# The last row tile without gathers: match-and-replace marks its four entries and TensorE multiplies them with g

## The chip, the core and the metric

The kernel runs on one core of one Trainium2 chip. The metric is device time in microseconds of one execution, the median of several. A core has TensorE (PE, matrix products into PSUM), VectorE (DVE), ScalarE (ACT), GpSimd (POOL) and the DMA queues, of which SyncE's (SP) and GpSimd's are used here. Each engine works through its own list of instructions in order; they wait for one another through semaphores.

## The reference

x is 1354 nodes with 64 features, adj a 1354 x 1354 matrix, stored dense, most of whose entries are zero, with a diagonal that is never zero. Everything is f32.

```python
h = jnp.maximum(_layernorm(x, axis=-1), 0.0)
S = _laplacian(adj)            # A * dinv[:, None] * dinv[None, :]
S = _poly(S, theta)            # I + S * t0 + S @ S * t1, t = sigmoid(theta)
S = _laplacian(S)
rank = jnp.argsort(jnp.argsort(-S, axis=-1), axis=-1)
S = S * jnp.where(rank < 4, 1.0, 0.0)
out = x + (S @ h) @ W.T + b
```

So each row of the final matrix keeps its four largest entries, and an output row is x + b plus four weighted rows of g = h @ W.T.

## The kernel before

**Tiles.** The 1354 rows are cut into ten tiles of 128 rows and a last one of 74 (`FULL` = 10, `LAST` = 74, `r = FULL` is the last row tile). The product S @ S is made row tile by row tile: `multiply` at L1029 accumulates a tile into one of two PSUM tensors `U[0]` and `U[1]` (tile m uses `U[m % 2]`), in three column chunks `CH` of 512, 512 and 330, each with three passes (high and low parts, L939) over 11 blocks of the contraction. The last row tile is the loop at L1061, which signals each finished chunk with `tail_chunk`.

**Ahead of the products.** g is computed once in the middle of tile 2 (`multiply_h`, L1021), copied to `h` and stored to DRAM as `g_scratch` by GpSimd (L391, L392). adj is staged in `row_stage` (two slots, tile m in slot m % 2), turned on VectorE (L674) and, for its mixed last blocks, on TensorE into the PSUM tensor `T` (`transpose_mixed`, L921). SP loads the stages in order; the last one is that of tile 10, in slot 0 (L338 to L341), issued by 168.87 us.

**Ranking a full tile.** ScalarE copies the product from `U` to one of six slots of `prod` (L519). `rank(r)` at L833 is VectorE's part: scale the columns into `V` (L838), add the diagonal (L841), take the eight largest (L844), scale four of them to weights (L849), search their positions (L851). GpSimd gathers the four rows of g per partition with four indirect DMAs (L407, two sets of buffers), and two tiles later VectorE adds the four terms to `y_out` (`add_terms`, L823). VectorE's order is written out by hand at L866 to L880.

**The last row tile.** From L883 on it is ranked straight from PSUM: a product per chunk (L886), the additions of tiles 8 and 9 between them, the maximum of the first two chunks (L892), the diagonal (L895), the maximum of the last chunk (L898), the maximum of both (L900), the search (L902), the weights (L903). Then GpSimd gathers four times (L417) and VectorE adds four times (L906). SP stores the ten full tiles when their terms are added (L344) and the last tile when its four terms are (L346); L347 waits for both stores.

TensorE's and ScalarE's lists end earlier: TensorE's with the last chunk, ScalarE's with the copy of tile 9's product at L578.

Of the kernel before, what the change touches and what calls it, by code (L numbers as in the profile page):

```python
# [33 lines left out]
def poly_graph_kernel(nc, x, adj, theta, W, b, out):  # L34
    f32, f32r, u32 = mybir.dt.float32, mybir.dt.float32r, mybir.dt.uint32
    ALU, ACT, AX = mybir.AluOpType, mybir.ActivationFunctionType, mybir.AxisListType

    P = 128
    N, F = x.shape
    FULL = N // P  # L40
    NT = FULL + 1
    LAST = N - FULL * P
# [8 lines left out]
    MAIN = FULL * P  # L51
    KEEP = 4
    EPS = 1e-5
    CUT16 = CUT // 16 * 16
    CH = [(c, min(c + 512, N)) for c in range(0, N, 512)]
    BLK = [range(c, min(c + 4, NB)) for c in range(0, NB, 4)]
# [15 lines left out]
    with ctx:  # L72
        def sb(name, shape, dt=f32):
            return ctx.enter_context(nc.sbuf_tensor(name, shape, dt))

        def sem(name):
            return ctx.enter_context(nc.semaphore(name))
# [10 lines left out]

        prod = sb("prod", [P, XR, N])
        stream = [prod[:, i, :] for i in (4, 3, 5)]  # L90
        V = sb("V", [P, N])
        vec_bc = sb("vec_bc", [P, N])
        y_out = sb("y_out", [P, NT, F])
        h = sb("h", [P, NT, F])
# [30 lines left out]
        WT_sb = b_bc[0:F, :]  # L125
        xc = prod[:, 2, 0:NT * F].rearrange("p (k f) -> p k f", f=F)
        LT2 = V[:, 0:MAIN]
        head_LT = LT[:, 0:8 * P].rearrange("p (a m q) -> p a m q", m=2, q=P)

# [4 lines left out]

        U = [ctx.enter_context(nc.psum_tensor(f"U{i}", [P, 3 * 512], f32)) for i in range(2)]
        T = ctx.enter_context(nc.psum_tensor("T", [P, 2, 512], f32))
        hT_ps = U[1][0:F, 0:N]
        WT_ps = U[1][0:F, 3 * 512 - F:3 * 512]
        g_ps = U[1][:, 0:NT * F].rearrange("p (k f) -> p k f", f=F)  # L140
# [33 lines left out]
            sem("slot_freed"), sem("V_ready"), sem("top_ready"), sem("index_ready"), sem("weight_ready"))  # L174
        gather_begun, term_added = sem("gather_begun"), sem("term_added")
        gather_in = [[sem(f"gather_in{i}_{j}") for j in range(KEEP)] for i in range(2)]
        out_stored = sem("out_stored")

# [13 lines left out]
            return min(k, MIX) + 1  # L193

        slots = [prod[:, i, :] for i in (4, 3, 5, 0, 1)] + [V[:, :]]
        MV1 = NB - HEAD
        loads = [(k, n % (RING + 2)) for n, k in enumerate(range(HEAD, NB))]
        loads += [(0, 0), (1, 1), (2, 2), (3, 5), (4, 0), (5, 1), (6, 2)]
# [49 lines left out]
        def _(sp):  # L249
# [88 lines left out]
            for m in range(LATE + 1, NT):  # L338
                sp.wait_ge(late_stage_in, stage_count(m - 1))
                sp.wait_ge(T_made, T_count(m - 2))  # L340
                load_stage(m, late_stage_in)  # L341

            sp.wait_ge(term_added, KEEP * FULL)
            sp.dma_start(full_tiles(out), y_out[:, 0:FULL, :]).then_inc(out_stored, 16)  # L344
            sp.wait_ge(term_added, KEEP * NT)
            sp.dma_start(out[FULL * P:N, :], y_out[0:LAST, FULL, :]).then_inc(out_stored, 16)  # L346
            sp.wait_ge(out_stored, 32)  # L347

        @block.gpsimd
        def _(pool):  # L350

            nc.gpsimd.memset(y_out[:, FULL, :], 0.0).then_inc(x_padded, 1)
            nc.gpsimd.memset(ident[:, :], 0.0).then_inc(ident_zero, 1)
            pool.wait_ge(ident_zero, 1)
            nc.gpsimd.affine_select(out=ident[:, :], in_=ident[:, :], compare_op=ALU.not_equal, fill=1.0,
                                    base=0, pattern=[[-1, P]], channel_multiplier=1).then_inc(ident_ready, 1)

            nc.gpsimd.memset(low_of_L[:, :], 0.0).then_inc(mix_step, 1)
            nc.gpsimd.memset(sign_of_A[:, :], 1.0).then_inc(mix_step, 1)
            nc.gpsimd.memset(low_of_A[:, :], 1.0).then_inc(mix_step, 1)  # L360
            pool.wait_ge(mix_step, 3)

            masks = [(low_of_L[:, 0:1], -1.0, LAST, -1), (low_of_L[:, 1:2], -1.0, CUT - LAST + 1, 1),
                     (sign_of_A[:, :], -1.0, LAST, -1), (low_of_A[:, :], 0.0, CUT - LAST + 1, 1)]
            for mask, fill, base, step in masks:
                nc.gpsimd.affine_select(out=mask, in_=mask, compare_op=ALU.is_gt, fill=fill, base=base,
                                        pattern=[[0, 1]], channel_multiplier=step).then_inc(masks_ready, 1)

            for m in range(HEAD):
                pool.wait_ge(stage_in[m], stage_count(m))  # L370
                nc.gpsimd.tensor_copy(row_stage[:, m, N:NS].rearrange("p (a q) -> p a q", a=2),
                                      row_stage[:, m, MAIN:N].unsqueeze(1).to_broadcast([P, 2, LAST])
                                      ).then_inc(head_again, 1)

            pool.wait_ge(x_in, 32)
            mean_bc = mean[:, :].unsqueeze(2).to_broadcast([P, NT, F])
            rstd_bc = rstd[:, :].unsqueeze(2).to_broadcast([P, NT, F])
            pool.wait_ge(ln_mean, 1)
            nc.gpsimd.tensor_tensor(xc, y_out[:, :, :], mean_bc, ALU.subtract).then_inc(ln_step, 1)
            pool.wait_ge(ln_step, 1)  # L380
            nc.gpsimd.tensor_tensor(h[:, :, :], xc, xc, ALU.mult).then_inc(ln_centered, 1)
            nc.gpsimd.tensor_scalar(xc, xc, 0.0, None, ALU.max).then_inc(ln_step, 1)
            pool.wait_ge(small_in, 32)
            nc.gpsimd.tensor_tensor(y_out[:, :, :], y_out[:, :, :],
                                    b_bc[:, :].unsqueeze(1).to_broadcast([P, NT, F]), ALU.add).then_inc(xb_ready, 1)
            pool.wait_ge(ln_step, 2)
            pool.wait_ge(ln_rstd, 1)
            nc.gpsimd.tensor_tensor(h[:, :, :], xc, rstd_bc, ALU.mult).then_inc(h_ready, 1)

            pool.wait_ge(g_copied, 1)  # L390
            pool.dma_start(full_tiles(g_dram), h[:, 0:FULL, :]).then_inc(g_stored, 16)  # L391
            pool.dma_start(g_dram[FULL * P:N, :], h[0:LAST, FULL, :]).then_inc(g_stored, 16)  # L392
            pool.wait_ge(g_stored, 32)

            nc.gpsimd.memset(mix_ident, 0.0).then_inc(mix_step, 1)
            for i, (block, shift) in enumerate([(0, 0), (0, -LAST), (1, CUT), (1, CUT - LAST)]):
                pool.wait_ge(mix_step, 4 + i)
                half = mix_ident[:, block * P:(block + 1) * P]
                nc.gpsimd.affine_select(out=half, in_=half, compare_op=ALU.not_equal, fill=1.0, base=shift,  # L400
                                        pattern=[[-1, P]], channel_multiplier=1).then_inc(mix_step, 1)
            pool.wait_ge(mix_step, 8)
            pool.sem_inc(mix_ident_ready, 1)

            def gather(q, nr):
                for j in range(KEEP):
                    nc.gpsimd.indirect_dma_start(  # L407
                        gathered[q][0:nr, j, :], None, g_dram[:, :],
                        bass.IndirectOffsetOnAxis(ap=index[0:nr, q, j:j + 1], axis=0)).then_inc(gather_in[q][j], 16)

            with pool.Fori(0, FULL // 2) as pair:
                for q in range(2):
                    pool.wait_ge(index_ready, 2 * pair + (q + 1))
                    pool.sem_inc(gather_begun, 1)
                    gather(q, P)
            pool.wait_ge(index_ready, NT)
            gather(FULL % 2, LAST)  # L417

        @block.scalar
        def _(act):  # L420
# [96 lines left out]
            def copy_product(m, p, slot):  # L517
                act.wait_ge(U_done, m + 1)
                nc.scalar.activation(prod_flat[:, bass.ds(slot * N, N)],  # L519
                                     U[p][:, 0:N], ACT.Copy).then_inc(U_copied, 1)  # L520
# [55 lines left out]
                step(2 * pair + 1, 1)  # L576
            act.wait_ge(slot_freed, FULL - (XR - 1))
            copy_product(FULL - 1, 1, (FULL - 1) % XR)  # L578

        @block.vector  # L580
        def _(dve):
# [18 lines left out]
            v.memset(zv[:, :], 0.0)  # L600
            v.memset(LT[:, NT * P:NP], 0.0)
            v.memset(vec_cols, 0.0)
            v.memset(deg[:, :], 1.0).then_inc(cleared, 1)

# [217 lines left out]
            def add_terms(r):  # L823

                nr, q = rows(r), r % 2
                for j in range(KEEP):
                    dve.wait_ge(gather_in[q][j], 16 * (r // 2 + 1))
                    if j:
                        dve.wait_ge(term_added, KEEP * r + j)
                    v.scalar_tensor_tensor(y_out[0:nr, r, :], gathered[q][0:nr, j, :], weight[0:nr, q, j:j + 1],  # L830
                                           y_out[0:nr, r, :], ALU.mult, ALU.add).then_inc(term_added, 1)
# [52 lines left out]
            for n, (c0, c1) in enumerate(CH):  # L884
# [5 lines left out]
                if n == 1:  # L890
# [8 lines left out]
            dve.wait_ge(top_ready, r + 2)  # L899
            v.max(top[0:LAST, :], top2[0:LAST, :]).then_inc(top_ready, 1)  # L900
            dve.wait_ge(top_ready, r + 3)
            v.max_index(index[0:LAST, r % 2, :], top[0:LAST, :], V[0:LAST, 0:N]).then_inc(index_ready, 1)  # L902
            v.tensor_scalar(weight[0:LAST, r % 2, :], top[0:LAST, 0:KEEP], c_col[0:LAST, r:r + 1], None,  # L903
                            ALU.mult).then_inc(weight_ready, 1)
            dve.wait_ge(weight_ready, r + 1)
            add_terms(r)  # L906

        @block.tensor
        def _(pe):
# [151 lines left out]
            for c0, c1 in CH:  # L1061
                for k in range(NT):
                    ins = three_passes(m % 2, k, c0, c1, LAST)
                ins.then_inc(tail_chunk, 1)

_INS = ["x", "adj", "L0_gnn_theta", "L0_gnn_W", "L0_gnn_b"]

# [17 lines left out]
```

## Time and profile before

| | us |
|---|---|
| median of 3 runs | 258.61 |
| lowest, highest | 257.24, 259.15 |
| time of the profiled execution | 259.46 |
| its span, first to last instruction | 257.2 |
| mean granted TensorE clock in it | 0.981 |

The profile is of one execution. Its span is shorter than its time by 2.3 us, which lies outside the instructions. In the rows further down times are microseconds from the span's start, unless marked ns; PEld is TensorE's weight load, which overlaps its matmuls; a line such as L902 is a line of the kernel before. "[1.39 <-DMA ...]" behind an instruction is the time its engine sat idle ahead of it, and what ended that. A matmul of f32 operands (not f32r) appears as two instructions. The clock column gives the granted share of TensorE's full clock, 1.00 being 2.4 GHz and 0.50 being 1.2 GHz.

### The profile page before, as it was taken

What the parts mean: (1) busy time and instruction counts of PE and PEld (TensorE: products, weight loads), DVE (VectorE), ACT (ScalarE), POOL (GpSimd) and SP (SyncE); (2) the same over time, 40 slices, a digit from 0 to 9 for tenths busy, and PEclk for the clock granted to TensorE, in tenths of its full rate; (3) what the DMA queues carried; (4) which work ended last, traced back from release to release, by engine and by line L of the source; (5) the groups of instructions that cost most, each with busy time, mean ns of one, the idle gap of its engine ahead of it and who ended that gap; (6) DMA issues with size and microseconds to landing.
All of it is one profiled execution on the core that took longest, in us unless ns stands there. A gap on an engine that the chain in (4) does not pass through costs nothing. (4 is left out here: it accounts for less than half of the span.)

```text
span 257.2 us, 3247 instructions
## 1 busy us (share of the span) xinstructions
PE 233.3 (91%) x1158; PEld 194.7 (76%) x1158; DVE 187.1 (73%) x305; ACT 89.7 (35%) x190; POOL 66.2 (26%) x72
## 2 busy tenths in 40 slices
PE   5889999979997999998999999999999999999700
PEld 5668888868895889887789888888888988866600
DVE  0695979979549699648797996997987967093631
ACT  3686793485411840202512512431252530200000
POOL 2000007500020400000038336526606071505052
PEclk9999999999999999999999999999999999999975
DMA  6977806532997129970841221121000000000100
GB/s 203 422 273 244 184 8 177 147 108 76 325 326 192 20 95 277 307 229 2 219 108 26 73 54 22 31 48 20 20 0 22 0 15 5 20 3 15 56 6 11
DMA packets 13310, 28.23 MB, mean 110 GB/s; under 512 B 4283, under 2 KB 8698, under 8 KB 13298
## 3 DMA queue, kind: packets, MB, share of 16 engines
q1 hardware_dynamic: 11650, 26.34, 34.0%
q0 software_dynamic: 1648, 1.74, 3.3%
q8 instruction: 6, 0.10, 0.2%
q14 instruction: 6, 0.05, 0.1%
HBM read 27.36 MB, written 0.71 MB: 109 GB/s over the span
## 5 line engine op out<-in xcount | busy, mean ns | idle before, releaser
L949 PE MATMUL U<-A_hi,L_lo 128*128 128x512 f32 (+3 forms) x321 | 119.4, 372 | 5.0 <-ACT prod L519 1.4
L950 PE MATMUL U<-A_lo,L_hi 128*128 128x512 f32 (+3 forms) x321 | 118.0, 368 | 0.0
L951 PE MATMUL U<-A_hi,L_hi 128*128 128x512 f32 (+3 forms) x321 | 117.9, 367 | 0.0
L949 PEld LDWEIGHTS U<-A_hi,L_lo 128*128 128x128 f32 (+1 forms) x321 | 59.2, 184 | 16.2 <-ACT prod L519 1.7
L951 PEld LDWEIGHTS U<-A_hi,L_hi 128*128 128x128 f32 (+1 forms) x321 | 59.0, 184 | 10.5
L950 PEld LDWEIGHTS U<-A_lo,L_hi 128*128 128x128 f32 (+1 forms) x321 | 59.1, 184 | 10.0
L407 POOL DMA_INDIRECT scrap<-g_scratch,scrap x24 | 27.0, 1125 | 88.3 <-DVE scrap L851 73.5
L452 ACT ACTIVATE LT<-LT,s 128x128 f32<-128x128 f32 x80 | 24.3, 389 | 39.0 <-DVE LT L674 39.0
L407 POOL DMA_INDIRECT h<-g_scratch,scrap x20 | 24.4, 1218 | 26.1 <-DVE scrap L851 21.2
L773 DVE CUSTOM_DVE_ANT_0 prod<-prod,vec_bc 128x1354 f32<-128x1354 f32 (+1 forms) x15 | 24.7, 1646 | 8.4 <-DMA prod<-in_adj_dram 7.3
L511 ACT ACTIVATE L_hi<-LT 128x1536 fp32r<-128x1536 f32 x8 | 11.9, 1487 | 33.1 <-DVE LT L723 32.2
L838 DVE TENSOR_TENSOR V<-prod,vec_bc 128x1354 f32<-128x1354 f32 x10 | 15.5, 1546 | 9.3 <-ACT prod L519 7.5
L519 ACT ACTIVATE prod<-U 128x1354 f32<-128x1354 f32 (+1 forms) x10 | 12.9, 1286 | 24.0 <-PE U L945 16.7
L674 DVE STREAM_TRANSPOSE LT<-row_stage 128x1280 f32<-128x1280 f32 x8 | 20.5, 2568 | 0.3
L743 DVE TENSOR_TENSOR L_lo<-LT,L_hi 128x1280 fp32r<-128x1280 f32 x8 | 11.9, 1486 | 10.0 <-ACT L_hi L511 10.0
L844 DVE MAX8 scrap<-V 128x8 f32<-128x1354 f32 x10 | 15.7, 1572 | 0.3
L851 DVE FIND_INDEX8 scrap<-scrap,V 128x8 uint32<-128x1354 f32 x10 | 15.6, 1561 | 0.0
L830 DVE SCALAR_TENSOR_TENSOR y_out<-scrap,y_out 128x64 f32<-128x64 f32 (+1 forms) x24 | 6.8, 283 | 9.2 <-DMA scrap<-g_scratch,scrap 7.7
L625 DVE TENSOR_TENSOR A_lo<-prod,A_hi 128x1354 fp32r<-128x1354 f32 x8 | 12.5, 1560 | 0.0
L945 PE MATMUL U<-A_lo,L_hi 94*128 94x512 f32 (+3 forms) x33 | 12.2, 369 | 0.0
L944 PE MATMUL U<-A_hi,L_hi 128*128 128x512 f32 (+3 forms) x33 | 12.2, 369 | 0.0
L434 ACT ACTIVATE A_hi<-prod 128x1354 fp32r<-128x1354 f32 x8 | 10.6, 1325 | 3.5 <-PE T L918 3.5
(136 smaller groups left out, 178.1 us busy)
## 6 DMA issues: line engine op xcount, KB each, us to landing
prod<-in_adj_dram SPq DMA_DIRECT2D x19, 677.0 KB, 6.4
row_stage<-in_adj_dram SPq DMA_DIRECT2D x32, 160.0 KB, 6.3
vec_bc<-vec_scratch SPq DMA_DIRECT2D x3, 677.0 KB, 4.2
row_stage<-in_adj_dram SPq DMA_DIRECT2D x2, 677.0 KB, 4.9
V<-in_adj_dram SPq DMA_DIRECT2D x2, 677.0 KB
prod<-in_adj_dram SPq DMA_DIRECT2D x2, 338.5 KB
scrap<-g_scratch,scrap POOLq DMA_INDIRECT x24, 2.5
V<-in_adj_dram SPq DMA_DIRECT2D x1, 338.5 KB
```

Source lines behind the costliest of these rows:

```text
L407: nc.gpsimd.indirect_dma_start(gathered[q][0:nr, j, :], None, g_dram[:, :], bass.IndirectOffsetOnAxis(ap=index[0:nr, q, j:j + 1], axis=0)) ...
L452: ins = nc.scalar.activation(block, block, ACT.Copy, scale=s[:, k:k + 1])
L519: nc.scalar.activation(prod_flat[:, bass.ds(slot * N, N)], U[p][:, 0:N], ACT.Copy).then_inc(U_copied, 1)
L625: v.tensor_tensor(A_lo[:, k, :], source(k), A_hi[:, k, :].bitcast(f32), ALU.subtract).then_inc(lo_ready, 1)
L674: v.transpose(main[:, 0:MAIN].rearrange("p (k b j) -> p b k j", b=GROUPS, j=G), row_stage_flat[:, bass.ds(p * NS, MAIN)].rearrange("p (b i ...
L773: v.tensor_tensor_reduce(out=scrap[0:rows(k), 0:N] if n == 0 and load in KEPT else tile, in0=tile, in1=vec_bc[0:rows(k), 0:N], scale=1.0, ...
L838: v.tensor_tensor(V[:, 0:N], prod[:, r % XR, :], vec_bc[:, 0:N], ALU.mult).then_inc(slot_freed, 1)
L844: v.max(top[:, :], V[:, 0:N]).then_inc(top_ready, 1)
L851: v.max_index(index[:, q, :], top[:, :], V[:, 0:N]).then_inc(index_ready, 1)
L949: mm.matmul(o, lo, A_hi[:, k, c0:c1], start=(k == 0), stop=False)
L950: mm.matmul(o, hi, A_lo[:, k, c0:c1], start=False, stop=False)
L951: return mm.matmul(o, hi, A_hi[:, k, c0:c1], start=False, stop=False)
```

## The change

Ahead of the last row tile, SP loads g in node order (block k of 128 nodes on 128 partitions) into slot 1 of `row_stage`, which tile 9 has left. After the eight largest are known, four of them are overwritten with a value that no entry has, and match-and-replace writes a copy of `V` in which the four largest are that value. The fifth to eighth needle match four pad columns behind `V`. A comparison and a multiplication per chunk then leave in `V` the four chosen entries and zeros. TensorE turns the 11 blocks of `V` (74 rows, up to 128 columns each) into PSUM, ScalarE copies them to SBUF, and TensorE multiplies them with g, accumulating over the 11 blocks. VectorE scales the result by `c_col` and adds it to `y_out` in one step. The search, the weights, the four gathers and the four additions of this tile are gone; the ten full tiles are as before.

```diff
+    ABSENT = -3.0e38
...
-        V = sb("V", [P, N])
+        V = sb("V", [P, N + KEEP])
...
+        g_nodes = row_stage[:, 1, 0:NT * F].rearrange("p (k f) -> p k f", f=F)
+        replaced = prod_flat[0:LAST, 4 * N:5 * N + KEEP]
+        chosen_T = LT[:, 0:NT * LAST]
...
+        chosen_ps = [T[:, 0, 0:4 * LAST], T[:, 1, 0:4 * LAST], U[1][:, 0:4 * LAST]]
+        last_ps = U[1][0:LAST, 512:512 + F]
...
 (SP)
+            sp.wait_ge(g_stored, 32)
+            sp.wait_ge(T_made, T_count(FULL - 1))
+            sp.dma_start(g_nodes[:, 0:FULL, :], g_dram[0:MAIN, :].rearrange("(k p) f -> p k f", p=P)).then_inc(g_loaded, 16)
+            sp.dma_start(g_nodes[0:LAST, FULL, :], g_dram[MAIN:N, :]).then_inc(g_loaded, 16)
             sp.wait_ge(term_added, KEEP * FULL)
             sp.dma_start(full_tiles(out), y_out[:, 0:FULL, :]).then_inc(out_stored, 16)
-            sp.wait_ge(term_added, KEEP * NT)
+            sp.wait_ge(last_added, 1)
...
 (GpSimd)
-            pool.wait_ge(index_ready, NT)
-            gather(FULL % 2, LAST)
...
 (ScalarE)
+            act.wait_ge(Llo_ready, FULL - 2 + NC)
+            for c, cols in enumerate(BLK):
+                act.wait_ge(chosen_turned, c + 1)
+                k0, width = cols[0], min(4, NT - cols[0]) * LAST
+                nc.scalar.activation(chosen_T[:, k0 * LAST:k0 * LAST + width], chosen_ps[c][:, 0:width],
+                                     ACT.Copy).then_inc(chosen_copied, 1)
...
 (VectorE, its start)
+            v.memset(V[:, N:N + KEEP], ABSENT)
...
 (VectorE, its end)
-            v.max_index(index[0:LAST, r % 2, :], top[0:LAST, :], V[0:LAST, 0:N]).then_inc(index_ready, 1)
-            v.tensor_scalar(weight[0:LAST, r % 2, :], top[0:LAST, 0:KEEP], c_col[0:LAST, r:r + 1], None,
-                            ALU.mult).then_inc(weight_ready, 1)
-            dve.wait_ge(weight_ready, r + 1)
-            add_terms(r)
+            v.memset(top[0:LAST, KEEP:8], ABSENT).then_inc(top_ready, 1)
+            dve.wait_ge(top_ready, r + 4)
+            v.match_replace(replaced, top[0:LAST, :], V[0:LAST, 0:N + KEEP], ABSENT).then_inc(V_ready, 1)
+            dve.wait_ge(V_ready, r + 2)
+            for c0, c1 in CH:
+                v.scalar_tensor_tensor(V[0:LAST, c0:c1], replaced[:, c0:c1], ABSENT, V[0:LAST, c0:c1],
+                                       ALU.is_equal, ALU.mult).then_inc(chosen, 1)
+            dve.wait_ge(last_summed, 1)
+            v.scalar_tensor_tensor(y_out[0:LAST, r, :], last_ps, c_col[0:LAST, r:r + 1], y_out[0:LAST, r, :],
+                                   ALU.mult, ALU.add).then_inc(last_added, 1)
...
 (TensorE, its end)
+            def turn_chosen(c):
+                pe.wait_ge(chosen, c + 1)
+                for k in BLK[c]:
+                    if k < NT:
+                        at = (k - BLK[c][0]) * LAST
+                        ins = mm.transpose(chosen_ps[c][0:rows(k), at:at + LAST], V[0:LAST, k * P:k * P + rows(k)],
+                                           ident[0:LAST, 0:LAST])
+                ins.then_inc(chosen_turned, 1)
+
+            def multiply_chosen(c):
+                pe.wait_ge(chosen_copied, c + 1)
+                for k in BLK[c]:
+                    if k < NT:
+                        ins = mm.matmul(last_ps, chosen_T[0:rows(k), k * LAST:(k + 1) * LAST], g_nodes[0:rows(k), k, :],
+                                        start=(k == 0), stop=(k == NT - 1))
+                return ins
+
+            pe.wait_ge(U_copied, FULL)
+            turn_chosen(0)
+            turn_chosen(1)
+            pe.wait_ge(g_loaded, 32)
+            multiply_chosen(0)
+            turn_chosen(2)
+            multiply_chosen(1)
+            multiply_chosen(2).then_inc(last_summed, 1)
```

## Rows read from the trace of the kernel before

**Rows 1.** The page, busy time of each engine, its share of the span and instructions.

```profile
...
PE 233.3 (91%) x1158; PEld 194.7 (76%) x1158; DVE 187.1 (73%) x305; ACT 89.7 (35%) x190; POOL 66.2 (26%) x72
...
```

**Rows 2.** The chain of waits, 236 to 258 us: start, length, what.

```profile
...
251.52 3.34 DMA scrap<-g_scratch,scrap
...
```

**Rows 3.** The timeline, 242.5 to 258 us: start, length, instruction, what ended the idle time.

```profile
...
242.67 0.31 PE L945 MATMUL U<-A_lo,L_hi 94*74 94x330 f32 x1
...
244.41 0.17 DVE L900 MAX8 scrap<-scrap 74x8 f32<-74x16 f32 x1
244.62 0.09 DVE L902 MATCH_VALUE_LOAD scrap<-scrap,V 74x8 f32 x1
244.70 1.56 DVE L902 FIND_INDEX8 scrap<-scrap,V 74x8 uint32<-74x1354 f32 x1
246.18 0.21 DVE L903 TENSOR_SCALAR scrap<-scrap,c_col 74x4 f32<-74x4 f32 x1
246.56 1.37 POOL L407 DMA_INDIRECT scrap<-g_scratch,scrap  x1 [9.28 <-DVE scrap L902]
...
255.19 0.25 SPq L346 DMA_DIRECT2D out_dram<-y_out  x1
```

**Rows 4.** Windows: busy time of each engine, granted clock, DMA share, GB/s.

```profile
...
246.50:247.20 0.70, 0.00 (x0) 0.00 (x0) 0.00 (x0) 0.00 (x0) 0.64 (x1) 1.00 0.00 0
247.30:257.20 9.90, 0.00 (x0) 0.00 (x0) 1.12 (x4) 0.00 (x0) 4.64 (x4) 0.50 0.08 10
...
```

**Rows 5.** VectorE's groups by shape: busy us, mean ns, idle before.

```profile
...
L674 DVE STREAM_TRANSPOSE LT<-row_stage 128x1280 f32<-128x1280 f32 x8 | 20.5, 2568 | 0.3
...
L838 DVE TENSOR_TENSOR V<-prod,vec_bc 128x1354 f32<-128x1354 f32 x10 | 15.5, 1546 | 9.3 <-ACT prod L519 7.5 <-issue 1.6
...
L629 DVE SCALAR_TENSOR_TENSOR A_lo<-prod,low_of_A,A_lo 94x1354 fp32r<-94x1354 f32 x1 | 1.6, 1618 | 0.0
L656 DVE SCALAR_TENSOR_TENSOR L_hi<-LT,low_of_L,L_hi 128x256 fp32r<-128x256 f32 x1 | 1.6, 1577 | 0.0
...
L902 DVE FIND_INDEX8 scrap<-scrap,V 74x8 uint32<-74x1354 f32 x1 | 1.6, 1558 | 0.0
...
L730 DVE SCALAR_TENSOR_TENSOR LT<-h,t,LT 128x256 f32<-128x256 f32 x1 | 0.5, 488 | 0.9 <-ACT LT L492 0.9
...
L603 DVE MEMSET deg<- 128x12 f32 x1 | 0.1, 68 | 0.0
```

**Rows 6.** TensorE's timeline, five stretches of it.

```profile
...
2.28 1.49 PE L957 MATMUL U<-ident 128*128 128x128 f32 x6
...
3.13 1.49 PE L957 MATMUL U<-ident 128*128 128x128 f32 x6
...
6.21 1.06 PE L957 MATMUL U<-ident 128*128 128x128 f32 x8
...
62.06 1.32 PE L1017 MATMUL U<-ident,h 128*64 128x128 f32 x11
...
71.34 2.58 PE L1025 MATMUL U<-b_bc,prod 64*128 64x64 f32 x22
...
```

**Rows 7.** ScalarE's groups by shape.

```profile
...
L440 ACT ACTIVATE LT<-T,s 128x256 f32<-128x256 f32 x10 | 4.6, 460 | 0.5 <-DVE s L641 0.5
...
L492 ACT ACTIVATE LT<-T,s 128x128 f32<-128x128 f32 x9 | 3.2, 352 | 0.7 <-PE T L923 0.7
...
```

**Rows 8.** The timeline around the last two turns of adj, 184 to 215 us.

```profile
...
185.33 0.43 PE L923 MATMUL T<-ident,row_stage 128*128 128x128 f32 x2 [0.24 <-DVE row_stage L677]
...
196.79 0.94 POOL L407 DMA_INDIRECT scrap<-g_scratch,scrap  x1 [0.30 <-issue]
...
214.18 1.44 DVE L830 SCALAR_TENSOR_TENSOR y_out<-scrap,y_out 128x64 f32<-128x64 f32 x4
...
```

**Rows 9.** DMA issues: transfer, queue, count, KB each, median us to landing.

```profile
...
scrap<-g_scratch,scrap POOLq DMA_INDIRECT x24, 2.5
...
g_scratch<-h POOLq DMA_DIRECT2D x1, 320.0 KB, 7.0
...
```

More of the change, by code:

```diff
@@ L176, in poly_graph_kernel @@
         gather_in = [[sem(f"gather_in{i}_{j}") for j in range(KEEP)] for i in range(2)]
+        g_loaded, chosen, chosen_turned, chosen_copied, last_summed, last_added = (
+            sem("g_loaded"), sem("chosen"), sem("chosen_turned"), sem("chosen_copied"), sem("last_summed"),
+            sem("last_added"))
         out_stored = sem("out_stored")
@@ L193, in lo_count @@
             return min(k, MIX) + 1
-        slots = [prod[:, i, :] for i in (4, 3, 5, 0, 1)] + [V[:, :]]
+        slots = [prod[:, i, :] for i in (4, 3, 5, 0, 1)] + [V[:, 0:N]]
         MV1 = NB - HEAD
```

## The prediction

> **What bounds the kernel now.** I read the page's busy shares first and the end of the chain of waits second. TensorE fills 91% of the span [rows 1], but the chain that ended last finishes in something else: from 251.52 on it is the fourth of four indirect gathers and its landing, 3.34 us [rows 2]. The timeline of the last 15 us shows the order [rows 3]: the last matmul starts at 242.67 and ends at 242.98, four short VectorE steps run to 244.58 (244.41 + 0.17), the index search ends at 246.26, the first of the four gathers starts on GpSimd at 246.56, the others follow 1.65 us apart ((251.52 - 246.56) / 3), and each addition starts when its rows have landed. The store is issued at 255.19 and the span ends at 257.2 [rows 4], so 2.0 us stand behind the issue. The stretch the change rewrites is 244.58 to 255.19, 10.61 us. TensorE and ScalarE do nothing in it.
>
> **What goes.** The search (1.56 us), the weights, the gathers and the landing waits, all on the path: the 10.61 us above. GpSimd's last work is then the fourth gather of tile 9, which ends at 237.28 (246.56 less the 9.28 idle ahead of it [rows 3]), behind the cover of the matmuls.
>
> **What comes, on VectorE.** Durations are those of [rows 5]. The small memset is 0.07, started 0.04 after its wait (the needle load starts at 244.62, when the maximum it waits for has ended at 244.58 [rows 3]; I use 0.04 for every handover, between engines too). Needle load: 0.08 ahead of the pass, as 244.62 to 244.70. Match-and-replace doesn't occur in the trace. Lower bound 1.56, the index search over the same row; upper bound 2.7, the 2.57 us of the transposing pass over 1280 elements scaled to 1358. I take 1.56: the search (one input, hardly an output) and the product (two inputs, a full output) both take 1.55 to 1.56 for 1354 elements, and this is another plain pass. It ends at 244.58 + 0.04 + 0.07 + 0.04 + 0.08 + 1.56 = 246.37.
>
> The three select-and-multiply pieces are scalar_tensor_tensor. That form takes 0.488 for 256 and 1.618 for 1354 elements, 1.03 ns each above 0.22: 0.75 for 512 and 0.57 for 330. Without a wait between two VectorE steps the second starts 0.08 before the first ends (246.18 against 246.26 [rows 3]). From 246.41 the pieces end at 247.16, 247.83 and 248.32.
>
> **What comes, on TensorE and ScalarE.** The new work is 11 turns (4, 4, 3), three PSUM copies and 11 multiplications, and an f32 multiplication is two matmul instructions (22 for 11 at L1025). TensorE takes them in written order: turn 0, turn 1, multiply 0, turn 2, multiply 1, multiply 2. The prices depend on the clock. At full clock eight 128x128 take 1.06 us, (1.06 - 0.28) / 7 = 0.112 apart; 22 with 64 moving columns take 2.58, still 0.112 apart (bound by 128 stationary columns); 11 turns take 1.32, 0.11 apart [rows 6]. The weights of the final multiplications are 74 columns wide: 0.112 x 74/128 = 0.065 each, an estimate. Right after the kernel's start, TensorE having done nothing before, the same 128x128 come in sixes of 1.49 us, and those seen from 2.28 and from 3.13 lie four instructions apart: 0.85 / 4 = 0.213 each, twice the time; one then lasts 1.49 - 5 x 0.213 = 0.42. I take these as the times at the lower of the two levels, 1.2 GHz, and use them as the price of half clock: 0.21 a turn, 0.13 a narrow matmul, 0.42 from start to end of the last of a burst. The first of a burst after a pause has 0.1 to 0.2 more.
>
> Copies on ScalarE from PSUM: 0.352 for 128, 0.460 for 256 elements [rows 7], 0.84 ns each; 296 elements give 0.49, 222 give 0.43.
>
> **The sum at half clock.** Turn 0 starts 247.20, ends 248.41; copy 0 ends 248.94. Turn 1 keeps TensorE to 249.05; multiply 0 (8 x 0.13) to 250.10; turn 2 to 250.64, done 250.85, its copy done 251.32, hidden behind multiply 1 (to 251.69); multiply 2's last ends 252.68. One addition from PSUM, 0.28, to 253.00; store issued 253.03. That is 255.19 - 253.03 = 2.16 us saved. **At full clock** the same walk: turn 0 done 247.91, copy 0 248.44, multiply 0 to 249.03, turn 2 done 249.50 and its copy 249.97 (now on the path), last matmul 250.60, store issued 250.95: 4.24 us saved.
>
> **Which clock.** The granted clock stands at 1.00 until 247.2 and at 0.50 from 247.3 on [rows 4]: it fell to the lower level 4.3 us after the last matmul ended, with TensorE idle. The first turn starts at 247.2, the same moment, 4.2 us into the same idle stretch. One profile doesn't show how that moment moves between executions. If it falls as late as the first multiplication, 249, turns 0 and 1 are cheap and about 2.9 is saved; so the half-clock case spans 2.1 to 2.9 and I take 2.4. The new work comes in short bursts with waits between them, far less than the unbroken matmuls under which the clock stood at 1.00, so I lean to the fall. The Trainium skill ("TensorE: Matmul & The Clock Gate", Part 4) adds a rule against this change: transposes do not count as TensorE being busy in the way matmuls do, so the turns would not hold the clock. By that rule the sum is the half-clock one, without it 4.2. No row of before shows turns alone against an idle engine.
>
> **What moves at no cost.** The load of g (347 KB, two SP issues) is put behind SP's last stage load and waits for the turn at 185.33 [rows 8]; SP then issues nothing else until the store of the full tiles. The store of g, 320 KB, landed in 7.0 us [rows 9], so g is there by about 193, 56 us early; if it weren't, TensorE would stop after turn 1. It can slow the gathers of tiles 6 and 7. Tile 6's last gather is issued by 197.7 (196.79 + 0.94) and its additions come at 214.18 [rows 8]: over 16 us, of which an undisturbed landing takes 2.5 [rows 9]. The copies stand last on ScalarE, which has been idle since tile 9's product. The pad's memset at the start lies beside the loads of the first tiles, which everything waits for; without that cover it would be 0.07. GpSimd's queue only loses work; the stores keep their order.
>
> **The base.** The profiled execution took 259.46 for a span of 257.2; the median of three runs is 258.61, 0.85 below it. I subtract savings from the median. A measurement of this kernel can tell about 1% (2.6 us) from no change.
>
> **The rivals.**
> (A, forecast, 0.57) The end chain runs mostly at half clock: 258.61 - 2.4 = 256.2, own range 255.7 to 256.6.
> (B, 0.33) The clock stays up through the turns, or falls only at their end: 258.61 - 4.2 = 254.4. For it: the clock held for 4.3 us of complete idleness [rows 4], and here work arrives before that. Against it: the fall came 0.06 us after the planned start.
> (C, 0.05) Match-and-replace costs 2 ns an element, 2.7 us: 1.1 less is saved in either case, 257.3 at half clock. For it, the transposing pass; against it, the search and the product at 1.15 ns.
> (D, slower, 0.04) VectorE's three select pieces are stretched. One scalar_tensor_tensor of 128x256 took 1.577 us where the same size took 0.488 [rows 5], 3.2 times, at a time when GpSimd was computing. At that factor the three pieces cost (0.75 + 0.75 + 0.57) x 2.2 = 4.6 more, giving 258.61 - 2.4 + 4.6 = 260.8. It decides for "slower than before" once they lose more than 2.4. Against it: GpSimd is idle after 237.3 in the new kernel.
> (E, 0.01) The ending isn't set by this path (GpSimd's closing work, say): 258.6.
>
> **How the numbers follow.** Predicted 256.1, A with a little room for the late fall. Low end 254.0, B with 0.4 more; high end 257.6, C at half clock with 0.3. Outside lie D, E and the edges: under 0.2. Faster by over 1% (below 256.0) takes nearly all of B (0.32) and of A the third in which the clock falls late or the base is drawn high (0.18): 0.50. Within 1%: the rest of A, C and E, 0.45. Slower: D, and a little of base drift, 0.05.
>
> **What would show it.** Match-and-replace at 1.56; pieces ending near 247.2, 247.8, 248.3; the first turn near 247.2; the granted clock of the windows around it; spacing of the turns 0.11 or 0.21 and of the last matmuls 0.065 or 0.13; the store issued at 251.0 or 253.0 (if the matmuls end at 242.98), 2.03 before the end. The prediction is wrong if TensorE waits for g, if a copy's handover is far above 0.04, or if anything before 244.58 moves.

## The result

Median 256.57 us over 14 runs (255.34 to 258.08), against 258.99 over 14 runs of the kernel before. The ratio is 0.9908 with a 95% interval of 0.9879 to 0.9937, a gain of 2.4 us. Timed again on another occasion (e10 below) it was 0.9894 (0.9826 to 0.9963). The profiled execution has a span of 254.6 us against 257.2 in the profile before.

The page's busy line of the changed kernel, which answers to [rows 1]:

```profile
...
PE 240.5 (94%) x1191; PEld 202.6 (80%) x1191; DVE 188.1 (74%) x306; ACT 91.0 (36%) x193; POOL 58.1 (23%) x68
...
```

TensorE is busier (233.3 to 240.5 us) and GpSimd less busy (66.2 to 58.1): the end of the kernel has moved from one to the other. The tail's share is 4.64 us more on TensorE (the window of 246.1 to 252.6 below) and 5.4 less on GpSimd (four gathers of 1.33 to 1.37); the rest of both differences lies ahead of the tail. The timeline of the end, which answers to [rows 3] (start, length, instruction, and in brackets the engine's idle time ahead of it and what ended that). L920 is the small memset, L922 match-and-replace, L925 the three select pieces, L1094 the turns, L594 the copies, L1102 the multiplications, L928 the addition, L359 the last store:

```profile
...
242.94 0.31 PE L968 MATMUL U<-A_lo,L_hi 94*74 94x330 f32 x1
...
244.68 0.17 DVE L918 MAX8 scrap<-scrap 74x8 f32<-74x16 f32 x1
244.92 0.06 DVE L920 MEMSET scrap<- 74x4 f32 x1
245.02 0.09 DVE L922 MATCH_VALUE_LOAD prod<-scrap,V 74x8 f32 x1
245.10 1.55 DVE L922 MATCH_REPLACE8 prod<-scrap,V 74x1358 f32<-74x1358 f32 x1
246.68 1.70 DVE L925 SCALAR_TENSOR_TENSOR V<-prod,V 74x512 f32<-74x512 f32 x3
...
247.52 1.26 PE L1094 MATMUL T<-ident,V 74*128 74x74 f32 x8 [4.27 <-DVE V L925]
248.34 0.90 ACT L594 ACTIVATE LT<-T 128x296 f32<-128x296 f32 x2 [23.30 <-PE T L1094]
...
248.90 1.24 PE L1102 MATMUL U<-row_stage,LT 128*74 128x64 f32 x8
...
249.94 0.58 PE L1094 MATMUL U<-ident,V 74*128 74x74 f32 x3
...
250.31 1.96 PE L1102 MATMUL U<-row_stage,LT 128*74 128x64 f32 x14
...
252.31 0.28 DVE L928 SCALAR_TENSOR_TENSOR y_out<-U,c_col,y_out 74x64 f32<-74x64 f32 x1 [3.93 <-PE U L1102]
252.62 0.24 SPq L359 DMA_DIRECT2D out_dram<-y_out  x1
```

The last product starts at 242.94 and, lasting 0.31, ends at 243.25, and the last store is issued at 252.62, 9.37 us later. Before, it was 255.19 - 242.98 = 12.21 us. So 2.84 us are gone from the tail; the last product itself ends 0.27 us later in this profile than in the one before. The rest behind the issue is as before, 2.0 us. I use this stretch, from the end of the last product to the issue of the last store, as the yardstick of all that follows: in the profiles taken, the last product ends anywhere from 241.6 to 246.4 for reasons that lie ahead of the change, and that scatter is larger than most effects looked for here. The stretch itself comes back to 0.02 us where the tail is the same: 12.20 in e8, 9.36 in e10, and 7.63 in both e1 and e5. The profiled executions of e1 and e9 are slow ones, over 1.5% above the fastest run of the same kernel; of them only the tail is read.

The windows on either side of the clock's fall, which answer to [rows 4]; the third figure from the right is the granted share of the clock:

```profile
...
243.30:245.90 2.60, 0.00 (x0) 0.00 (x0) 2.40 (x7) 0.00 (x0) 0.00 (x0) 1.00 0.08 29
246.10:252.60 6.50, 4.64 (x33) 4.28 (x33) 2.53 (x5) 1.19 (x3) 0.00 (x0) 0.50 0.00 0
...
```

The clock stood at 1.00 until 245.9 and at 0.50 from 246.1 on: it fell 2.8 us after the last product ended, with TensorE idle, and 1.5 us before the first turn. The whole tail on TensorE runs at 1.2 GHz. The chain of waits (start, length, what) shows what the tail is made of now, in place of the gathers of [rows 2]:

```profile
...
245.02 1.64 DVE prod L922 x2
...
247.52 1.26 PE T L1094 x8
...
248.90 1.24 PE U L1102 x8
...
250.52 1.77 PE U L1102 x14
...
```

No DMA and no GpSimd is left in it. Between these pieces lie 0.14 us before the turns and 0.12 before the first multiplications (the gaps from 247.38 to 247.52 and from 248.78 to 248.90).

### The profile page after: what moved, and what is told of

It reads as the page before. It is cut to its first block and busy times, and to the rows that moved or that the text cites. A ratio compares the mean times of both kernels' runs of the same rounds, so it can differ in the third digit from the quotient of the medians.

```text
span 254.6 us, 3315 instructions
## 1 busy us (share of the span) xinstructions
PE 240.5 (94%) x1191; PEld 202.6 (80%) x1191; DVE 188.1 (74%) x306; ACT 91.0 (36%) x193; POOL 58.1 (23%) x68
## 5 line engine op out<-in xcount | busy, mean ns | idle before, releaser
L972 PEld LDWEIGHTS U<-A_hi,L_lo 128*128 128x128 f32 (+1 forms) x321 | 59.8, 186 | 15.1 <-ACT prod L530 1.8
L974 PEld LDWEIGHTS U<-A_hi,L_hi 128*128 128x128 f32 (+1 forms) x321 | 59.6, 186 | 10.6
L973 PEld LDWEIGHTS U<-A_lo,L_hi 128*128 128x128 f32 (+1 forms) x321 | 59.7, 186 | 10.0
L420 POOL DMA_INDIRECT scrap<-g_scratch,scrap x20 | 22.5, 1123 | 81.6 <-DVE scrap L869 77.0
L463 ACT ACTIVATE LT<-LT,s 128x128 f32<-128x128 f32 x80 | 24.3, 389 | 36.4 <-DVE LT L692 36.4
L420 POOL DMA_INDIRECT h<-g_scratch,scrap x20 | 22.6, 1131 | 25.0 <-DVE scrap L869 20.1
L530 ACT ACTIVATE prod<-U 128x1354 f32<-128x1354 f32 (+1 forms) x10 | 12.9, 1286 | 24.3 <-PE U L968 17.1
L594 ACT ACTIVATE LT<-T 128x296 f32<-128x296 f32 x2 | 0.8, 417 | 23.4 <-PE T L1094 23.3
```

The lines of the kernel that those rows point to most:

```text
L420: nc.gpsimd.indirect_dma_start(gathered[q][0:nr, j, :], None, g_dram[:, :], bass.IndirectOffsetOnAxis(ap=index[0:nr, q, j:j + 1], axis=0)) ...
L463: ins = nc.scalar.activation(block, block, ACT.Copy, scale=s[:, k:k + 1])
L972: mm.matmul(o, lo, A_hi[:, k, c0:c1], start=(k == 0), stop=False)
L973: mm.matmul(o, hi, A_lo[:, k, c0:c1], start=False, stop=False)
L974: return mm.matmul(o, hi, A_hi[:, k, c0:c1], start=False, stop=False)
```

## The experiments

e2, e3, e5, e6 and e7 ran once each (254.61, 258.95, 254.61, 261.06 and 254.58 us, beside medians of the kernel before of 259.26 for e2 and e3 and 259.20 for the others). One execution scatters by more than the effects looked for (the kernel before took 257.24 to 261.92), so of these only the stretch and the rows of the tail are read. e1, e4 and e10 ran four times, e9 six times and e8 ten times; where a ratio to the kernel before is given, the kernel before ran beside them.

### e7: three of the four gathers taken out of the kernel before

```diff
-            gather(FULL % 2, LAST)
+            nc.gpsimd.indirect_dma_start(gathered[0][0:LAST, 0, :], None, g_dram[:, :], ...)   # entry 0 alone
...
-            add_terms(r)
+            # one scalar_tensor_tensor, entry 0 alone
```

SP's wait ahead of the last store is for one term instead of four.

> The kernel before, with one of the last tile's four gathers and additions (three of its four terms are left out). If the gathers stand one behind another on the path, as the prediction says, the stretch from the last product to the store's issue falls by three times 1.65, from 12.2 to 7.3. If the landing of the first gather takes most of it, it falls by less than 3.

The timeline of its end:

```profile
...
243.00 0.31 PE L949 MATMUL U<-A_lo,L_hi 94*74 94x330 f32 x1
...
246.90 1.37 POOL L417 DMA_INDIRECT scrap<-g_scratch,scrap  x1 [9.29 <-DVE scrap L904]
250.25 0.28 DVE L909 SCALAR_TENSOR_TENSOR y_out<-scrap,y_out 74x64 f32<-74x64 f32 x1 [3.53 <-DMA scrap<-g_scratch,scrap]
250.56 0.25 SPq L346 DMA_DIRECT2D out_dram<-y_out  x1
```

The last product ends at 243.31 here, so the stretch is 250.56 - 243.31 = 7.25 us, 4.96 less than 12.21: three times 1.65. The additions of the tile (0.28 each) were not what set the pace; what did was each further gather on GpSimd, 1.34 of busy time and 0.30 between two of them in the profile before. One gather with its landing costs 3.3 us (246.90 to 250.25).

### e8: the load of g alone, added to the kernel before

```diff
+            sp.dma_start(g_nodes[:, 0:FULL, :], g_dram[0:MAIN, :].rearrange("(k p) f -> p k f", p=P)).then_inc(g_loaded, 16)
+            sp.dma_start(g_nodes[0:LAST, FULL, :], g_dram[MAIN:N, :]).then_inc(g_loaded, 16)
             sp.wait_ge(term_added, KEEP * FULL)
```

The rows are not used; SP waits for them at the very end.

> The kernel before with nothing of the change but the load of g into the free slot (the rows are not used). If the load is hidden, as the prediction says, the ratio to the kernel before is 1.000 within 0.005 and the stretch after the last product stays at 12.2. If the load costs something on the way (its 1280 rows of 256 bytes against the gathers), the ratio is above 1.005.

Ratio 1.0008 (0.9974 to 1.0043), stretch 12.20. The load is hidden, within what this interval can tell (0.4% is 1.1 us of the whole time). In the changed kernel it is issued here:

```profile
...
186.11 0.40 SPq L354 DMA_DIRECT2D row_stage<-g_scratch  x1
...
```

### e1: TensorE kept busy through the pause

```diff
             pe.wait_ge(U_copied, FULL)
+            for _ in range(15):
+                mm.matmul(U[1][:, 1024:1024 + P], ident[:, :], ident[:, :], start=True, stop=True)
             turn_chosen(0)
```

> Fifteen f32 multiplications of 128x128 (30 instructions, about 3.4 us) are put ahead of the first turn into an unused part of PSUM. Theory 1 (the tail is as long as it is because TensorE runs at half clock in it): the granted clock stays at 1.00 through the turns, the 22 last matmuls lie 0.065 apart instead of 0.127, the turns closer than 0.125, and from the last product to the issue of the last store it is about 1.5 to 2 us less than the 9.4 of the changed kernel, 7.4 to 7.9. Theory 2 (the tail waits for VectorE and for handovers, the clock hardly matters): the clock stays up and the stretch is still above 9 us. Against the kernel before the ratio would be 0.984 by theory 1, 0.991 by theory 2.

The timeline (L1108 is the filling work) and a window over the whole tail:

```profile
...
244.17 0.32 PE L968 MATMUL U<-A_lo,L_hi 94*74 94x330 f32 x1
244.32 3.51 PE L1108 MATMUL U<-ident 128*128 128x128 f32 x30
...
248.66 1.08 PE L1094 MATMUL T<-ident,V 74*128 74x74 f32 x8 [0.83 <-DVE V L925]
...
249.80 0.71 PE L1102 MATMUL U<-row_stage,LT 128*74 128x64 f32 x8
...
250.55 1.22 PE L1102 MATMUL U<-row_stage,LT 128*74 128x64 f32 x14
...
252.12 0.24 SPq L359 DMA_DIRECT2D out_dram<-y_out  x1
```

```profile
...
246.00:253.00 7.00, 4.76 (x50) 4.11 (x48) 3.77 (x8) 1.19 (x3) 0.00 (x0) 1.00 0.00 1
...
```

The clock stays at 1.00. The last product ends at 244.49, so the stretch is 252.12 - 244.49 = 7.63, 1.74 less than in the changed kernel. Eight multiplication instructions take 0.71 instead of 1.24, the last 14 take 1.22 instead of 1.96. VectorE's part is untouched, and the turns, whose groups still wait for VectorE's pieces, gain only 0.18 of 1.26. The tail is 12.21 - 7.63 = 4.58 us shorter than in the kernel before. The ratio to that kernel is 0.9778, and its interval, 0.9697 to 0.9858, holds the 0.982 that 4.58 us less would give. Theory 1 stands and theory 2 falls.

### e5: the same, with turns as the filling work

```diff
-            for _ in range(15):
-                mm.matmul(U[1][:, 1024:1024 + P], ident[:, :], ident[:, :], start=True, stop=True)
+            for _ in range(30):
+                mm.transpose(U[1][:, 1024:1024 + P], ident[:, :], ident[:, :])
```

(against e1)

> As the run that held the clock with 30 matmul instructions between the last product and the first turn, but with 30 turns (transposes of the identity) in their place, at the same spacing of 0.11. Theory 1 (turns count as work for the clock as matmuls do): the granted clock stays at 1.00 through the tail and the stretch from the last product to the store's issue is about 7.6. Theory 2 (the rule of the Trainium skill, TensorE: Matmul & The Clock Gate, Part 4: turns do not count): the clock falls 2.8 to 4.8 us after the last product as in the kernels without a hold, and the stretch is about 9.4.

The timeline and the window:

```profile
...
242.72 0.31 PE L968 MATMUL U<-A_lo,L_hi 94*74 94x330 f32 x1
242.87 3.44 PE L1108 MATMUL U<-ident 128*128 128x128 f32 x30
...
247.21 1.08 PE L1094 MATMUL T<-ident,V 74*128 74x74 f32 x8 [0.90 <-DVE V L925]
...
250.66 0.24 SPq L359 DMA_DIRECT2D out_dram<-y_out  x1
```

```profile
...
246.00:253.00 7.00, 3.24 (x36) 2.54 (x34) 2.41 (x5) 1.19 (x3) 0.00 (x0) 1.00 0.01 3
...
```

The last product ends at 243.03: the stretch is 7.63 again, and the clock stands at 1.00. Thirty turns (0.109 us apart) held it as thirty matmul instructions did. The Trainium skill ("TensorE: Matmul & The Clock Gate", Part 4) says that transposes don't count as TensorE being busy in the way matmuls do. For holding a clock that is up, this measurement goes against it. Whether turns would also raise a clock that has fallen, no run here shows. The prediction had used that rule as support for the half-clock case. The case came true for another reason: the clock had fallen before the first turn.

### e3 and e6: what paces a turn at half clock

```diff
-                        ins = mm.transpose(chosen_ps[c][0:rows(k), at:at + LAST], V[0:LAST, k * P:k * P + rows(k)],
-                                           ident[0:LAST, 0:LAST])
+                        ins = mm.matmul(chosen_ps[c][0:rows(k), at:at + P], V[0:LAST, k * P:k * P + rows(k)],
+                                        ident[0:LAST, 0:P], start=True, stop=True)
```

> Each turn is a plain multiplication (two instructions) with 128 moving columns of the identity instead of 74. If a turn at half clock is paced by its moving columns, the turns' instructions lie 0.21 apart, against 0.125 with 74; if it is paced by its 128 stationary columns (what the prediction took), the spacing stays as it was, 0.125. The tail is some 3 us longer by the first, since there are twice as many instructions.

```profile
...
247.18 3.25 PE L1094 MATMUL T<-ident,V 74*128 74x128 f32 x16 [4.26 <-DVE V L925]
...
```

The expectation of the first case came true (0.213 between the starts of two instructions, 0.112 until the clock fell among the first five), but it doesn't decide anything: I had changed two things at once, the width and the kind. With 128 columns on both sides, either could set the pace. e6 puts the width back and keeps the kind:

```diff
-                        ins = mm.transpose(chosen_ps[c][0:rows(k), at:at + LAST], V[0:LAST, k * P:k * P + rows(k)],
-                                           ident[0:LAST, 0:LAST])
+                        ins = mm.matmul(chosen_ps[c][0:rows(k), at:at + LAST], V[0:LAST, k * P:k * P + rows(k)],
+                                        ident[0:LAST, 0:LAST], start=True, stop=True)
```

> Each turn is a plain f32 multiplication with the identity (two instructions), still with 74 moving columns. The transposes with 74 moving and 128 stationary columns lay 0.125 apart at half clock. If plain f32 multiplications are paced by the larger side, here the 128 stationary columns (at full clock those of g lay 0.112 apart with 64 moving columns), their instructions lie 0.21 apart and the tail is as long as with 128 moving columns, 12.0. If the moving columns set the pace in either kind, they lie 0.125 apart, a group of four takes 1.0 us against 0.5, and the tail is about 10.7.

```profile
...
244.57 0.31 PE L968 MATMUL U<-A_lo,L_hi 94*74 94x330 f32 x1
...
249.15 3.67 PE L1094 MATMUL T<-ident,V 74*128 74x74 f32 x16 [4.27 <-DVE V L925]
...
253.60 1.33 PE L1094 MATMUL U<-ident,V 74*128 74x74 f32 x6
...
257.03 0.24 SPq L359 DMA_DIRECT2D out_dram<-y_out  x1
```

The stretch is 257.03 - 244.88 = 12.15, and the instructions still lie 0.213 apart with 74 moving columns; only where the stationary side is the last block, with 74 columns too, did two lie 0.122 apart. So a plain f32 multiplication is paced by its stationary columns here, and the transposes of the changed kernel, with the same 128 stationary and 74 moving columns, lie 0.125 apart at half clock and 0.065 at full (e1). It is the kind that makes the difference. A transpose goes by its moving columns: with 128 of them e5's turns lay 0.109 apart at full clock, against 0.065 with 74. Had the turns been written as multiplications with the identity, the change would have gained nothing: a tail of 12.15 against 12.21.

### e2: all turns ahead of the multiplications

```diff
             turn_chosen(1)
+            turn_chosen(2)
             pe.wait_ge(g_loaded, 32)
             multiply_chosen(0)
-            turn_chosen(2)
             multiply_chosen(1)
```

> The third group of turns is put ahead of the first group of multiplications. In the changed kernel TensorE stood still from the start of its eighth turn to 248.87, waiting for ScalarE's copy. If TensorE's own queue is what sets the tail's end, the third group fills that pause and the stretch from the last product to the store's issue falls by 0.3 us to about 9.1. If the copy of the third group sets the end, nothing changes.

```profile
...
241.52 0.31 PE L968 MATMUL U<-A_lo,L_hi 94*74 94x330 f32 x1
...
247.53 2.98 PE L1102 MATMUL U<-row_stage,LT 128*74 128x64 f32 x22
...
250.85 0.24 SPq L359 DMA_DIRECT2D out_dram<-y_out  x1
```

The last product ends at 241.83, the stretch is 9.02, 0.35 less. The 22 multiplication instructions now run without a break (2.98 us), and TensorE's own list sets the end, not the copies.

### e4: a threshold in place of match-and-replace

The pad's memset at the start is gone too. Entries equal to the fourth largest would all be kept, which the reference and the ten full tiles don't do.

```diff
-            v.memset(top[0:LAST, KEEP:8], ABSENT).then_inc(top_ready, 1)
-            dve.wait_ge(top_ready, r + 4)
-            v.match_replace(replaced, top[0:LAST, :], V[0:LAST, 0:N + KEEP], ABSENT).then_inc(V_ready, 1)
-            dve.wait_ge(V_ready, r + 2)
             for c0, c1 in CH:
-                v.scalar_tensor_tensor(V[0:LAST, c0:c1], replaced[:, c0:c1], ABSENT, V[0:LAST, c0:c1],
-                                       ALU.is_equal, ALU.mult).then_inc(chosen, 1)
+                v.scalar_tensor_tensor(V[0:LAST, c0:c1], V[0:LAST, c0:c1], top[0:LAST, KEEP - 1:KEEP],
+                                       V[0:LAST, c0:c1], ALU.is_ge, ALU.mult).then_inc(chosen, 1)
```

> Match-and-replace, its needle load and the small memset are left out: each piece is V times (V >= the fourth largest), in one step, so entries equal to the fourth largest would all be kept. If VectorE's pass stands wholly on the path, the stretch from the last product to the store's issue falls by the 1.75 to 1.85 us that memset, load and pass took, to about 7.6, and by more if the turns then start before the clock falls; ratio to the kernel before about 0.984. If TensorE sets the tail regardless of when the turns start, less than 1 us is gained.

```profile
...
244.47 0.31 PE L963 MATMUL U<-A_lo,L_hi 94*74 94x330 f32 x1
...
246.21 0.17 DVE L917 MAX8 scrap<-scrap 74x8 f32<-74x16 f32 x1
246.42 1.88 DVE L920 SCALAR_TENSOR_TENSOR V<-V,scrap 74x512 f32<-74x512 f32 x3
...
247.31 1.05 PE L1089 MATMUL T<-ident,V 74*128 74x74 f32 x8 [2.53 <-DVE V L920]
...
251.85 0.24 SPq L359 DMA_DIRECT2D out_dram<-y_out  x1
```

The last product ends at 244.78: the stretch is 7.07, 2.30 less than in the changed kernel. From the end of the last maximum to the first select piece it is 246.42 - 246.38 = 0.04 instead of 246.68 - 244.85 = 1.83, so 1.79 is VectorE's pass. The other 0.5 is the clock's: it fell 3.95 us after the last product here, at 248.7, and the first eight turns and the start of the first multiplications ran at full clock. Ratio to the kernel before 0.9779 (0.9683 to 0.9874).

### e9: threshold, order and hold together; e10: the changed kernel again

e9 is e4 with e2's order and six filling multiplications (12 instructions) ahead of the first turn.

> The threshold in place of match-and-replace (entries equal to the fourth largest would all be kept), the three groups of turns ahead of the multiplications, and six f32 multiplications (12 instructions, 1.35 us) between the last product and the first turn. If the three savings add up (2.3 for the threshold, which already contains some of the clock's, 0.2 for the order at full clock, about 1 for the rest of the clock), the stretch from the last product to the store's issue is 5.4 to 5.8 and the ratio to the kernel before about 0.975. If VectorE's three pieces now set the tail, the clock gives nothing more and it stays above 6.5.

```profile
...
246.07 0.32 PE L963 MATMUL U<-A_lo,L_hi 94*74 94x330 f32 x1
246.22 1.50 PE L1103 MATMUL U<-ident 128*128 128x128 f32 x12
...
248.03 1.88 DVE L920 SCALAR_TENSOR_TENSOR V<-V,scrap 74x512 f32<-74x512 f32 x3
...
250.21 1.62 PE L1097 MATMUL U<-row_stage,LT 128*74 128x64 f32 x22
...
252.18 0.24 SPq L359 DMA_DIRECT2D out_dram<-y_out  x1
```

The last product ends at 246.39: the stretch is 5.79, at the upper end of the expected 5.4 to 5.8. Ratio to the kernel before 0.976 (0.970 to 0.982), median 253.09 against 258.8 for the kernel before, run beside it. The clock stood at 1.00 through the tail. It is 3.6 us less tail than the changed kernel and 6.4 less than before. Its price is e4's: entries equal to the fourth largest would all be kept.

> The changed kernel once more, beside the others on one chip: a ratio of 0.991 within 0.004, a stretch of 9.2 to 9.5 if the clock has fallen before the first turn (4.2 us after the last product), down to 8.8 if it falls during the turns.

Ratio 0.9894 (0.9826 to 0.9963), stretch 9.36, with the clock falling 4.1 us after the last product, 0.2 before the first turn.

## Why the prediction was right, and where it was not

The direction, the size and the mechanism held: 2.4 us was forecast for the half-clock case and 2.4 was measured (258.99 x 0.0092). That the two agree to a tenth is luck. The tail itself got 2.84 us shorter, the interval of the whole time allows 1.6 to 3.1, and within the sum a term that was too dear and others that were too cheap partly cancelled. The gain of 0.92% (0.6 to 1.2 by the interval) also lies just short of the 1% that the prediction gave 0.50 to pass. Step by step:

- **The gathers are the path.** Held; with three of the four taken out together (e7) the stretch fell by 4.96, three times 1.65.
- **Match-and-replace.** 1.56 forecast, 1.55 measured. Rival C (2.7) is out, and D too: the three select pieces took 1.70 together, where 0.75 + 0.75 + 0.57 less two overlaps of 0.08 gave 1.91. Each piece of 512 took 0.69, the 0.75 was 0.06 too high.
- **The copies.** 0.49 and 0.43 forecast, 0.42 and 0.36 measured, 0.07 too high each.
- **Handovers.** I took 0.04 for all, from two VectorE steps. From VectorE to TensorE it was 0.15 (247.37 to 247.52), from ScalarE to TensorE about the same (248.76 to 248.90), from TensorE to ScalarE 0.10, from TensorE to VectorE 0.04. This step was wrong by about 0.3 us in total (0.11, 0.10 and 0.06), and hidden in the sum by cheaper steps.
- **The turns.** This is the term that was mis-sized. I priced a turn at 0.21 at half clock and 0.11 at full, saying that 128 stationary columns bound it; that was read off plain multiplications (L1025) and 128-wide ones. It was 0.125 in the changed kernel and 0.065 in e1. A row of the kernel before spoke against the reading: the 11 turns of L1017 [rows 6] have only 64 stationary columns and 128 moving ones (128*64 128x128) and still lie 0.11 apart. The first group of four took 0.72 from first start to last end instead of 1.21, and the third held TensorE for 0.37 instead of 0.54.
- **The price of half clock** was taken from the kernel's start, where the spacing was 0.213 but the clock column reads 1.00 (2.3 to 4.1 us). That was inferred from the spacing; e3 and e6 bear it out, with 0.213 at a granted 0.50.
- **The narrow multiplications.** 0.13 at half clock and 0.065 at full forecast; 0.127 and 0.067 measured.
- **The sum.** The store was to be issued 10.05 us after the last product (253.03 - 242.98) at half clock and 7.97 at full (250.95 - 242.98); measured 9.37 and, with the clock held, 7.63. Both sums are too long, by 0.68 and 0.34. At half clock 0.42 of it had arisen by the start of the first multiplication (6.07 after the last product forecast, 5.65 measured), where the cheaper turns and copies outweigh the handovers; 0.17 is the third group of turns and 0.08 the last 14 multiplications. What was waited for there also differed: by the forecast TensorE was still at its eighth turn, by the profile it stood waiting for the first copy. That is the gap that e2 fills.
- **The clock.** It fell ahead of the first turn in the changed kernel (2.8 and 4.1 us after the last product), as rival A said. The moment moves: 4.3 before, and 3.4, 4.8, 3.0, 4.0, 4.8 and 1.9 us after the last product in e2, e3, e6, e4, e7 and e8. The first turn comes at 4.2 to 4.3 us, so it was cold for most and not for all (in e3 the clock fell at 247.7, just after the turns' first five instructions). I had allowed for a late fall with savings up to 2.9; with the turns as they turned out, a fall before the first turn alone gave 2.84. So the forecast of 2.4 for the tail was 0.4 too small; against the medians it came out even, which the interval of 1.6 to 3.1 us allows.
- **Rival B** (full clock) did not come by itself, but e1 shows that it was there to be had for 15 idle multiplications: a tail 4.58 us shorter, where 4.24 was forecast.
- **No cost elsewhere.** Held for the load of g, within the 0.4% of e8; g was there when TensorE needed it. For the rest, the gain in whole time, 1.6 to 3.1 us, holds the 2.84 of the tail, so no cost shows, but one of some tenths could hide in it.

## What to carry to other kernels

A serial chain of DMA issues at the end of a kernel can be traded for TensorE work. But that work is done on an engine that has stood idle, 4.3 us here, and in these profiles the clock fell 1.9 to 4.8 us after the last product. So price it at the lower clock, or keep the engine busy with dummy work up to its start. Turn f32 with a transpose and not with a multiplication by the identity. And ask whether the pass that marks the entries is needed at all: where ties don't matter, comparing with the fourth largest saved 1.79 us, as much as holding the clock (1.74).

## What the runs showed of the hardware that I had not expected

**The clock also falls in the middle of the kernel, with TensorE fully busy.** Windows of the changed kernel, and of the kernel before over the same stretch:

```profile
...
71.50:74.00 2.50, 2.50 (x20) 2.10 (x19) 1.07 (x2) 0.00 (x0) 0.00 (x0) 1.00 1.05 347
75.40:78.70 3.30, 3.30 (x14) 3.30 (x13) 3.27 (x6) 0.09 (x1) 1.42 (x2) 0.50 1.04 323
78.80:82.00 3.20, 3.20 (x20) 3.07 (x20) 3.20 (x3) 0.98 (x4) 0.00 (x0) 1.00 0.77 196
...
```

```profile
...
75.40:78.70 3.30, 3.30 (x24) 3.29 (x22) 2.01 (x3) 0.00 (x0) 1.04 (x2) 1.00 1.04 334
...
```

From 75.4 to 78.7 the changed kernel's profile has the clock at 0.50, though TensorE was busy all the time; just ahead of it, from 72 to 74.5, lie the 22 small multiplications that make g. In the profile before, the same multiplications were followed by no fall. The same dip stands at about 75 in the profiles of e2, e4, e9 and e10, and another, between 121 and 130, in those of e3, e6, e7 and e9, there after a pause of TensorE. The dip at 75 is in five of the nine profiles that have the change and in none of the three that don't (before, e7, e8), which is too few to tell. But half clock ahead of the tail isn't peculiar to the change: the mean clock of several executions of the kernel before is 0.966 to 0.972, below the 0.976 of e8's profile, in which the fall at the end comes earliest and is the only one.

**What makes the last product early or late** is in part these dips and in part pauses of TensorE. e3's pause:

```profile
...
121.83 0.79 PE L972 MATMUL U<-A_hi,L_lo 128*128 128x512 f32 x1 [2.35 <-DVE L_hi L755]
...
```

The same 100 product instructions, from 103 to 106 us on, took 21.8 and 21.9 us in e10 and e2, where TensorE paused for no more than 0.4 at a time. They took 23.0 to 24.3 in the six profiles with a pause of 1.2 to 2.6 us and no fall (before, changed, e1, e4, e5, e8), and 24.9 to 26.7 in the four with a pause of 2.4 to 2.9 and the fall behind it. The pause is a wait for VectorE's `L_hi`. The dip at 75 counts for less: the 50 product instructions from about 70.5 us on took 13.5 us in the five profiles with it, 12.0 in e3, e7 and e8, which have neither dip nor pause there, and 12.9 to 14.5 in the four others, in which TensorE paused instead (0.5 to 2.1 in all). Why VectorE is early in one execution and late in another stays open.

**Plain f32 multiplications and transposes are paced by different sides**, 0.213 against 0.125 us at half clock for 128 stationary and 74 moving columns (e6 against the changed kernel). The multiplications kept 0.213 with 128 moving columns (e3) and came down to 0.127 with 74 stationary ones; the transposes went from 0.065 to 0.109 at full clock with 128 moving columns (e5).
